# Perceiver layer on one core: causal mask moved from TensorE to VectorE, gate by one matmul, and every engine's order of steps rewritten

## Chip, cores and metric

The kernel runs on 1 core of a Trainium2 chip. The metric is device time in microseconds (us) of one execution, from start to end of the program.

## The reference

For each of 16 batches, x is 128 tokens of width 512 and the context is 2048 rows of width 512, all float32. Three residual layers are computed.

```
x += softmax(layernorm(x) @ ctx^T) @ ctx                      # cross attention, no projections
x += causal attention of layernorm(x): q, k, v through folded weights, 16 heads of 32,
     rotary on half of q and k, scores * 32**-0.5 masked above the diagonal, then @ Wc
x = x + z + sum_e gate_e * (z @ A_e^T) @ B_e^T, z = layernorm(x)   # 2 of 8 experts, chosen by token 0
```

## The kernel before

One batch is worked at a time, but in a software pipeline: while one batch's cross attention runs, the self attention and the experts of the batch before are worked in between. Each engine has a string of letters, and each letter is a step; the helper `in_order` issues FIRST, and then ROUND again and again until all steps are out. SKIP leaves out letters of the first rounds, so that steps of different batches can stand in one round. Steps wait on semaphores for each other, and an engine works strictly in its own order. So the strings are the whole schedule, and a step that is not ready holds everything behind it on its engine.

The context comes in 16 pieces of 128x1024 per batch (eight transposed for the scores, eight plain for the values) through six raw slots, in the order of SyncE's string. ScalarE (`high_part`, H) rounds each piece to its high part (five slots), VectorE or GpSimd (`low_part`, L; four of sixteen on GpSimd) subtracts to get the low part, and TensorE multiplies high x high, high x low and low x high in float32r.

TensorE's letters: Q turns the normed tokens; S is one piece of cross scores (6 matmuls of 512 columns), two pieces fill one of four chunks; T turns a chunk of probabilities (4 transposes); V is one piece of cross values (6 matmuls); n, p (three, 12 matmuls each), r (two) make q, k and v of the self attention; s is `self_scores`; t turns one quarter of the self probabilities, v multiplies it with the values; y and o are the output projection (12 matmuls); f, g, m, e are the expert layer: turn, `gate`, `middle`, `experts_out`; W folds weights at the beginning.

VectorE's: M moves a chunk of scores out of PSUM with its maximum, N is the maximum over the chunks; T and l are low parts of probabilities and queries; s is `self_maxima`, h the low part of a quarter of self probabilities, c sums and divides one quarter of y; X, o, e write residual sums, Q, z, n, f are statistics and norms; m scales the middle of the experts, g and i choose and weigh the experts, r and v work on the rotary and the values. ScalarE's: E exponentiates a chunk, T makes its high part, x is `self_exps`, q and k copy q and k out, and so on. GpSimd takes inverse roots, some low parts, rotary sums. SyncE's: P a context piece, x tokens, E the expert weights (after the gate's choice), O the store.

PSUM has eight banks: two for cross scores (`bank_s`, which also take turned queries and probabilities), one for the cross output (`bank_o`), one for turned tiles (`bank_t`), four for self attention (`bank_b`). Output projection uses `bank_b[2]`, the expert layer `bank_b[3]`. So `self_scores`, which needs all four, waits for `summed`: the last step on VectorE of the batch before.

`self_scores` (L389) first puts the mask into the four banks, one bf16 matmul of identity by mask of 512 columns for each, and adds 16 small float32 matmuls with K = 32 to it (L395; the profile counts 32). `self_maxima` (L718) is one reduction over 128x512 for each of four banks. The gate (L437) is four float32 matmuls of one token column, broadcast to 128 columns, by the router's 8 columns; the profile counts 8 for them.

Between a batch's scores and its values the steps depend on each other one by one: the last S piece, then M and N on VectorE, E on ScalarE, T on TensorE, T on ScalarE and VectorE, then V on TensorE. TensorE's own order there is, before, S s T T T V t, in which S and T, V belong to one batch and s, t to the batch before it.

Of the kernel before, what the change touches and what calls it, by code (L numbers as in the profile page):

```python
# [33 lines left out]

LOW_BY = "dddpdddpdddpdddp"
# [4 lines left out]
    "pe": "QSWSWSSSWSWWSSTWWTVVTWVWVTWVVWWVQVnSppSSSSrSrSSpTTsVTtVVtvtVVTtvVvQvVyVoSSSSnfSgpSppmrSreSsTTVtT"  # L40
          "tVVvt",
    "act": "HHQHHWHWHHWHHWWHETEWEHTHWHETWWTHHWHWWWQHWHnHHrHHrHHqHkHHHEEvTEuETHxxmHTxHmmHxT",
    "dve": "QLzLlLWLMMWQLLWMWMLNWLTLWTWLWTRLTzWWLWWWXlnLaLWrQLLrMLLMMLMNLvLTsssTLhsTLRcLzhhTchccLyLlX",
    "pool": "1LL1LL2Lrr1Lv",
    "sp": "PxPPPPPPPxPPPPPPPPPPPPPPPPPPPPPPPPPPPxPPPPPPPPPPPPPPPPx",
}
SKIP = {
# [5 lines left out]
}  # L53
# [8 lines left out]
ONCE = {"peW": 12, "actW": 14, "dveW": 14, "spP": STREAM.count("w")}  # L62


def in_order(engine, steps):

    taken, skip = dict.fromkeys(steps, 0), dict(SKIP[engine])
    total = {letter: NB * ROUND[engine].count(letter) + ONCE.get(engine + letter, 0) for letter in steps}

    def take(letter):  # L70
        if taken[letter] < total[letter]:
            steps[letter](taken[letter])
            taken[letter] += 1
# [3 lines left out]
    while taken != total:  # L77
        for letter in ROUND[engine]:
            if skip.get(letter, 0):
                skip[letter] -= 1  # L80
            else:
                take(letter)

# [19 lines left out]
def perceiver(nc, x, ctxT, ctx, wdT, up, wc, expA, expB, const_t, ident_t, out):  # L103
    with ExitStack() as stack:
# [45 lines left out]
        ident_b = sb("identity_16", [P, P], BF16)  # L150
        mask_b = sb("mask_16", [P, T], BF16)
# [10 lines left out]
        gt = sb("gate_scratch", [P, 8])  # L162

# [34 lines left out]
        gates_ready = sem("gates_ready")  # L198
        mid_scaled, summed, w_low, powm_set = sem("mid_scaled"), sem("summed"), sem("weights_low"), sem("minus_half_set")
        mask_ready = sem("mask_ready")  # L200
# [15 lines left out]

        every_fourth = lambda ap, j: ap.rearrange("p (g j d) -> p g j d", g=HG, j=4)[:, :, j, :]
# [52 lines left out]
        def tensor(eng):  # L270
# [89 lines left out]
            def project_in(k):  # L360
# [4 lines left out]
                if b:  # L365
                    if j < 2:
                        go.wait_ge(y_moved, 4 * (b - 1) + j + 1)
                    else:
                        go.wait_ge(attended, b)
# [10 lines left out]
            def self_scores(b):  # L380
                go.wait_ge(mask_ready, 2)
# [4 lines left out]
                if b:  # L386
                    go.wait_ge(summed, b)
                for j in range(4):
                    eng.matmul(bank_b[j][:, :].rearrange("p (g t) -> p g t", g=HG), ident_b[:, :],  # L389
                               mask_b[:, :].unsqueeze(1).to_broadcast([P, HG, T]), start=True, stop=False)  # L390
                for g in range(HG):
                    cols = slice(g * T, (g + 1) * T)
                    for j in range(4):
                        rows = slice(j * DH, (j + 1) * DH)
                        last = eng.matmul(bank_b[j][:, cols], qT[rows, cols], kT[rows, cols], start=False,  # L395
                                          stop=g == HG - 1)
# [24 lines left out]
            def project_out(b):  # L421
                go.wait_ge(tok_low, 2 * b + 2)
                go.wait_ge(w_low, 14)
                go.wait_ge(y_moved, 4 * b + 3)
                project(bank_b[2], wc_hi, wc_lo, 0).then_inc(attended_raw, 1)
# [490 lines left out]
```

## Time and profile before

| what | us |
|---|---|
| median of 3 runs | 857.11 (853.14 to 860.74) |
| the profiled execution | 858.95 |
| its span, first to last instruction | 857.2 |
| outside the span | 1.75 |
| TensorE busy (matmuls) | 790.2 |
| VectorE busy | 671.4 |

The span is what the rows below divide. Busy time of TensorE counts overlapping matmuls once; their durations are longer than the distance of their starts, so distances are used where one follows another.

### The profile page before, as it was taken

The page shows a single profiled execution, that of the slowest core. Times are in us where ns is not written, and L with a number is a line of the kernel's source. Part 1 is how long each engine was busy: PE and PEld are TensorE (multiplying, and loading weights), DVE is VectorE, ACT ScalarE, POOL GpSimd, SP SyncE. Part 2 cuts the span into 40 slices and gives each one's busy share as a digit, 9 for nine tenths or more (in the row PEclk, how much of TensorE's full clock was granted, in tenths as well). Part 3 has the DMA queues.
Part 4 walks back from the last instruction along what each step waited for, and adds up shares of the span by engine and source line. Part 5 has one row for each costly group of instructions (what it writes and reads, how often), then busy time and mean ns, then how long its engine had stood idle before and what let it go on. Part 6 is the DMA issues. An engine that isn't in the chain of part 4 may idle for free.

```text
span 857.2 us, 13475 instructions
## 1 busy us (share of the span) xinstructions
PE 790.2 (92%) x4768; PEld 632.8 (74%) x4768; DVE 671.4 (78%) x1329; ACT 520.0 (61%) x959; POOL 291.8 (34%) x165
## 2 busy tenths in 40 slices
PE   4898999998999999999999999999999999999863
PEld 3787767786877787787778777787778787777642
DVE  3557797888889798888888897988888897978342
ACT  3455854848576684948486665849485766747230
POOL 1112434243353524244243535242342535322100
PEclk9989999999999999999999999999999999999865
DMA  8666736455565565765565655656556755560101
GB/s 292 239 228 237 262 136 238 147 185 193 173 239 181 204 200 164 240 194 191 182 246 172 221 174 197 221 171 226 179 210 184 242 190 195 187 206 28 26 13 37
DMA packets 63442, 159.64 MB, mean 186 GB/s; under 512 B 22288, under 2 KB 22544, under 8 KB 63376
## 3 DMA queue, kind: packets, MB, share of 16 engines
q1 hardware_dynamic: 62944, 158.36, 56.1%
q8 instruction: 38, 0.62, 0.3%
q10 hardware_dynamic: 432, 0.43, 0.1%
q14 instruction: 28, 0.23, 0.1%
HBM read 154.57 MB, written 4.19 MB: 185 GB/s over the span
## 4 chain that ended last, share of the span: by engine, by line
PE 71%; DVE 14%; issue 7%; ACT 4%; DMA 3%; SPq 1%; POOL 0%; ACTq 0%; POOLq 0%; DVEq 0%
PE bank_cross_out L335 6%; PE bank_cross_out L338 6%; PE bank_cross_out L336 6%; PE bank_scores L312 6%; PE bank_scores L309 5%; PE bank_scores L310 5%; PE bank_self L282 5%; PE bank_self L275 5%; PE bank_self L284 4%; DVE ctx_low L613 4%; PE bank_self L283 4%; PE bank_scores L275 4%; PE bank_self L349 3%; DVE stats L599 3%; PE bank_transposed L275 2%
## 5 line engine op out<-in xcount | busy, mean ns | idle before, releaser
L469 ACT ACTIVATE ctx_high<-ctx_raw 128x1024 fp32r<-128x1024 f32 x256 | 263.4, 1073 | 78.4 <-PE bank_scores L312 38.1
L824 POOL TENSOR_TENSOR ctx_low<-ctx_raw,ctx_high 128x1024 fp32r<-128x1024 f32 x64 | 172.8, 2699 | 306.6 <-ACT ctx_high L469 306.6
L613 DVE TENSOR_TENSOR ctx_low<-ctx_raw,ctx_high 128x1024 fp32r<-128x1024 f32 x192 | 245.4, 1282 | 12.2 <-ACT ctx_high L469 12.0
L309 PE MATMUL bank_scores<-ctx_high,cross_qT_high 128*128 128x512 f32 x256 | 111.2, 434 | 1.4 <-DVE cross_qT_low L630 1.4
L335 PE MATMUL bank_cross_out<-ctx_high,cross_probT_high 128*128 128x512 f32 x256 | 110.2, 430 | 0.7 <-DVE cross_probT_low L655 0.7
L312 PE MATMUL bank_scores<-ctx_low,cross_qT_high 128*128 128x512 f32 x256 | 103.5, 404 | 2.8 <-DVE ctx_low L613 2.8
L840 POOL TENSOR_TENSOR qk_roped<-qk_roped,rope_scratch 128x256 f32<-128x256 f32 x32 | 49.1, 1533 | 156.2 <-DVE qk_roped L704 156.2
L310 PE MATMUL bank_scores<-ctx_high,cross_qT_low 128*128 128x512 f32 x256 | 101.8, 398 | 0.0
L338 PE MATMUL bank_cross_out<-ctx_low,cross_probT_high 128*128 128x512 f32 x256 | 101.4, 396 | 0.0
L336 PE MATMUL bank_cross_out<-ctx_high,cross_probT_low 128*128 128x512 f32 x256 | 100.5, 393 | 0.0
L818 POOL TENSOR_TENSOR stats<-stats,minus_half 128x1 f32<-128x1 f32 x48 | 53.0, 1105 | 71.6 <-DVE stats L603 71.6
L282 PE MATMUL bank_self<-wqkv_high,tokensT_high 128*128 128x512 f32 x192 | 77.1, 402 | 0.0
L551 ACT ACTIVATE self_scores<-bank_self,self_max 128x128 f32<-128x128 f32 x256 | 74.1, 434 | 3.4 <-DVE self_max L718 3.4
L284 PE MATMUL bank_self<-wqkv_high,tokensT_low 128*128 128x512 f32 x192 | 75.6, 394 | 0.0
L283 PE MATMUL bank_self<-wqkv_low,tokensT_high 128*128 128x512 f32 x192 | 75.4, 393 | 0.0
L312 PEld LDWEIGHTS bank_scores<-ctx_low,cross_qT_high 128*128 128x128 f32 x256 | 49.1, 192 | 20.5 <-DVE ctx_low L613 9.0
L309 PEld LDWEIGHTS bank_scores<-ctx_high,cross_qT_high 128*128 128x128 f32 x256 | 49.3, 193 | 12.9 <-issue 3.6
L310 PEld LDWEIGHTS bank_scores<-ctx_high,cross_qT_low 128*128 128x128 f32 x256 | 49.4, 193 | 12.3 <-issue 3.6
L718 DVE TENSOR_REDUCE self_max<-bank_self 128x4 f32<-128x512 f32 x64 | 43.4, 684 | 18.0 <-PE bank_self L395 18.0
L338 PEld LDWEIGHTS bank_cross_out<-ctx_low,cross_probT_high 128*128 128x128 f32 x256 | 48.3, 189 | 11.0
L275 PE MATMUL bank_scores<-identity,cross_prob 128*128 128x128 f32 x256 | 41.1, 284 | 14.4 <-DVE cross_probT_low L655 10.4
L335 PEld LDWEIGHTS bank_cross_out<-ctx_high,cross_probT_high 128*128 128x128 f32 x256 | 48.7, 190 | 7.3 <-DVE cross_probT_low L655 0.9
(105 smaller groups left out, 1487.2 us busy)
## 6 DMA issues: line engine op xcount, KB each, us to landing
ctx_raw<-ctxT SPq DMA_DIRECT2D x128, 512.0 KB, 4.3
ctx_raw<-ctxN SPq DMA_DIRECT2D x128, 512.0 KB, 4.6
ctx_raw<-wdT SPq DMA_DIRECT2D x12, 512.0 KB, 4.3
x_in<-x SPq DMA_DIRECT2D x16, 256.0 KB, 4.9
expert_A<-expA SPq DMA_DIRECT2D x32, 128.0 KB, 2.6
expert_B<-expB SPq DMA_DIRECT2D x32, 128.0 KB, 2.9
out<-x_normed_third SPq DMA_DIRECT2D x16, 256.0 KB, 4.2
ctx_raw<-wc SPq DMA_DIRECT2D x2, 512.0 KB, 3.9
```

Source lines behind the costliest of these rows:

```text
L275: last = eng.transpose(bank[:, i * P:(i + 1) * P], tile, ident[:, :])
L282: eng.matmul(bank[:, :], sh, wh, start=c == 0, stop=False)
L284: last = eng.matmul(bank[:, :], sl, wh, start=False, stop=c == KD - 1)
L309: eng.matmul(bank, qh, th, start=kk == 0, stop=False)
L310: eng.matmul(bank, ql, th, start=False, stop=False)
L312: last = eng.matmul(bank, qh, tl, start=False, stop=kk == 3)
L335: eng.matmul(bank_o[:, :], ph, vh, start=g == 0 and tile == 0, stop=False)
L336: eng.matmul(bank_o[:, :], pl, vh, start=False, stop=False)
L338: last = eng.matmul(bank_o[:, :], ph, vl, start=False, stop=g == NCH - 1 and tile == 3)
L469: eng.activation(hi[:, n % SPLIT, :], raw[:, slot, :], ACT.Copy).then_inc(ctx_high, 1)
L613: eng.tensor_tensor(lo[:, n % SPLIT, :], raw[:, C_PLACE[n] % RAW, :], f32(hi[:, n % SPLIT, :]), ALU.subtract).then_inc(low_dve, 1)
L824: eng.tensor_tensor(lo[:, n % SPLIT, :], raw[:, C_PLACE[n] % RAW, :], f32(hi[:, n % SPLIT, :]), ALU.subtract).then_inc(low_pool, 1)
```

## The change

The mask leaves TensorE. ScalarE copies q with the negative scale, so that the scores are negated; the mask constant is +1e30 above the diagonal instead of -1e30. VectorE adds the mask to each 128x128 block of scores in place in PSUM and takes the minimum in the same instruction (16 instructions per batch where there were 4); the exponential then has scale -1. The casts of mask and identity to bf16 go away. The gate's product of token 0 with the router's weights is taken on VectorE (a multiplication of 32 elements and a sum to 8), and TensorE sums over the partitions with one float32 matmul by ones. For the last two batches the output projection goes to `bank_s[0]` and the expert layer to `bank_s[1]`. A new TensorE step D makes eight transposes of the identity into a bank that nothing reads: eleven before and within the first batch, eight within the last. All strings are new, and a LAST string is added for each engine, which writes out the rest (from batch 14 on for TensorE, from 8 to 12 on for others).

```diff
+WIDE = NB - 2
+WARM, WARM_EARLY = 19, 11
 FIRST = {
-    "pe": "QSWSWSSSWSWWSSTWWTVVTWVWVTWVVWWVQVnSppSSSSrSrSSpTTsVTtVVtvtVVTtvVvQvVyVoSSSSnfSgpSppmrSreSsTTVtT"
-          "tVVvt",
+    "pe": "DDDDDQDWSSWWSSSSSSWDWTWTWVVWWTVWTWVWVVQDVVDDDSnSSpSSpSprrSSsTTtVTtVVtvVtTVvvvVQVyVSoSSSnfSpgpSpr"
+          "mSerSsTTVtVTvttV",
...
 ROUND = {
-    "pe": "eSsTTTVtVtVvTvtVVtvVQvVyVoSSSSnfSgppSpmSrr",
-    "act": "TETxxHEmmxTxmHHTmHHQyHHHHnfHHHgrrHHvqkuHHEE",
-    "dve": "NsTsTsLsLRhhcTchLThccLylLXoLMnfLaLgirLMQLrLLMmvezM",
-    "pool": "LLvLL23r1r",
-    "sp": "PPPPOPPPPPxEPPPPPPP",
+    "pe": "QvVyVSoSSSnfSpgppSSmrreSsTTVtVTtvVVtvTtVVv",
+    "act": "nHfHrgHrHHvqHukHEETExxTmxEHmTxHmTHmHHQHyHHH",
+    "dve": "mLLeMNssTssLzhTcLhTcLhThccLlLyRXLonMfLaGLLgQrMLirMv",
+    "pool": "rLvLL23rL1",
+    "sp": "PPPxPPPEPPPOPPPPPPP",
 }
+ROUNDS = 12
+LAST = {
...
+    "pe": "QvVVySoSSnSfSgppSpmrrSeSsTtTTVVtVvVtTtVvvVvQVVySSSonSSSpfpgSpSrrmeTsTTVVtVVTvtVQtvvtVvVyVSSoSSnf"
+          "pSgppSmrSSreTsVTttTVtvVVvtTVvVvVyVonDpprfpgrsDtttvtvmvvDyeoDfgDDDDme",
...
+out_bank = lambda b: bank_s[0] if b >= WIDE else bank_b[2]
+expert_bank = lambda b: bank_s[1] if b >= WIDE else bank_b[3]
...
             def self_scores(b):
-                for j in range(4):
-                    eng.matmul(bank_b[j][:, :].rearrange("p (g t) -> p g t", g=HG), ident_b[:, :],
-                               mask_b[:, :].unsqueeze(1).to_broadcast([P, HG, T]), start=True, stop=False)
...
             def gate(b):
-                for c in range(KD):
-                    last = eng.matmul(bank_b[3][:, 0:E], tT3[:, c * P:c * P + 1].to_broadcast([P, P]),
-                                      wr[:, c * E:(c + 1) * E], start=c == 0, stop=c == KD - 1)
+                go.wait_ge(gate_products, b + 1)
+                eng.matmul(expert_bank(b)[:, 0:E], ones[:, :], gsum[:, :], start=True, stop=True).then_inc(gate_logits, 1)
...
+            def keep_busy(k):
+                go.wait_ge(ident_landed, 16)
+                if k >= WARM_EARLY:
+                    go.wait_ge(crossed, NB)
+                for _ in range(2):
+                    transpose4((bank_t if k < WARM_EARLY else bank_o)[:, :], [ident[:, :]] * 4)
...
             def self_maxima(k):
-                eng.tensor_reduce(smax[:, j, :], bank_b[j][:, :].rearrange("p (g t) -> p g t", g=HG), AX.X, ALU.max,
-                                  negate=True).then_inc(self_max, 1)
+                for g in range(HG):
+                    scores = bank_b[j][:, g * T:(g + 1) * T]
+                    last = eng.tensor_tensor_reduce(scores, scores, mask, 1.0, -MASK, ALU.add, ALU.min,
+                                                    smax[:, j, g:g + 1])
+                last.then_inc(self_max, 1)
...
+            def gate_product(b):
+                token0 = tT3[:, :].rearrange("p (c t) -> p c t", c=KD)[:, :, 0]
+                go.wait_ge(third_copied, b + 1)
+                step(eng.tensor_tensor(gprod[:, :, :], token0.unsqueeze(1).to_broadcast([P, E, KD]),
+                                       wr.rearrange("p (c e) -> p e c", c=KD), ALU.mult))
+                last_step()
+                eng.tensor_reduce(gsum[:, :], gprod[:, :, :], AX.X, ALU.add).then_inc(gate_products, 1)
```

## Rows read from the trace of the kernel before

**Rows 1.** The page, part 1: busy time of each engine over the span.
```profile
PE 790.2 (92%) x4768; PEld 632.8 (74%) x4768; DVE 671.4 (78%) x1329; ACT 520.0 (61%) x959; POOL 291.8 (34%) x165
```

**Rows 2.** Stretches cut at starts of L395: window, busy and count by engine, clock, DMA.
```profile
98.90:150.70 51.80, 47.83 (x279) 37.17 (x278) 45.30 (x82) 29.82 (x53) 20.06 (x12) 0.97 0.56 188
533.60:581.00 47.40, 46.32 (x287) 37.12 (x286) 40.67 (x83) 31.74 (x60) 18.80 (x11) 1.00 0.60 199
772.10:815.60 43.50, 38.34 (x235) 29.89 (x234) 25.68 (x60) 19.22 (x46) 8.95 (x8) 0.92 0.08 22
815.60:857.20 41.60, 20.58 (x119) 14.49 (x118) 14.44 (x37) 7.91 (x23) 0.55 (x1) 0.62 0.09 24
```

**Rows 3.** Timeline, all engines, one middle batch: start, duration, engine, instruction.
```profile
532.36 0.39 PE L312 MATMUL bank_scores<-ctx_low,cross_qT_high 128*128 128x512 f32 x1
...
532.59 1.04 PE L389 MATMUL bank_self<-mask,identity 128*128 128x512 bf16 x4
...
532.79 0.69 DVE L637 TENSOR_SCALAR_CACHE_REDUCE cross_prob<-bank_scores 128x512 f32<-128x512 f32 x1 [0.25 <-PE bank_scores L312]
...
533.56 1.17 PE L395 MATMUL bank_self<-kT,qT 32*128 32x128 f32 x32
533.81 0.71 ACT L483 ACTIVATE cross_prob<-cross_prob,cross_neg_max 128x512 f32<-128x512 f32 x1
...
534.66 1.36 PE L275 MATMUL bank_scores<-identity,cross_prob 128*128 128x128 f32 x8
...
535.98 0.69 DVE L655 TENSOR_TENSOR cross_probT_low<-bank_scores,cross_probT_high 128x512 fp32r<-128x512 f32 x1 [0.49 <-ACT cross_probT_high L492]
...
536.82 0.63 PE L275 MATMUL bank_scores<-identity,cross_prob 128*128 128x128 f32 x4 [0.80 <-DVE cross_probT_low L655]
...
537.21 0.47 PE L335 MATMUL bank_cross_out<-ctx_high,cross_probT_high 128*128 128x512 f32 x1
```

**Rows 4.** Timeline of PE: the gate matmuls of one middle batch and what follows.
```profile
516.72 0.95 PE L437 MATMUL bank_self<-constants,ffn_tokensT 128*128 128x8 f32 x8
517.52 0.47 PE L282 MATMUL bank_self<-wqkv_high,tokensT_high 128*128 128x512 f32 x1
```

**Rows 5.** Timeline of DVE: starts of instructions that follow one another with no wait.
```profile
511.91 0.68 DVE L637 TENSOR_SCALAR_CACHE_REDUCE cross_prob<-bank_scores 128x512 f32<-128x512 f32 x1
512.52 0.08 DVE L637 DVE_READ_ACCUMULATOR cross_prob<-bank_scores 128x1 f32 x1
...
520.99 0.49 DVE L702 TENSOR_TENSOR rope_scratch<-bank_self,constants 128x128 f32<-128x128 f32 x2 [1.14 <-ACT qk_roped L519]
521.39 0.41 DVE L704 TENSOR_TENSOR qk_roped<-bank_self,constants 128x256 f32<-128x256 f32 x1
...
537.79 0.68 DVE L718 TENSOR_REDUCE self_max<-bank_self 128x4 f32<-128x512 f32 x1
538.38 1.22 DVE L613 TENSOR_TENSOR ctx_low<-ctx_raw,ctx_high 128x1024 fp32r<-128x1024 f32 x1
```

**Rows 6.** Busy time by stretch, where the granted clock is low.
```profile
42.00:50.20 8.20, 8.20 (x44) 7.72 (x43) 3.50 (x5) 5.47 (x11) 0.31 (x1) 0.60 0.71 240
797.70:804.40 6.70, 6.01 (x20) 4.93 (x21) 2.37 (x10) 1.08 (x3) 0.00 (x0) 0.52 0.09 21
824.00:857.20 33.20, 15.51 (x56) 10.35 (x54) 8.92 (x25) 2.17 (x5) 0.55 (x1) 0.55 0.09 24
```

**Rows 7.** Timeline of PE: first and last stretch.
```profile
22.14 0.63 PE L312 MATMUL bank_scores<-ctx_low,cross_qT_high 128*128 128x512 f32 x1
...
41.46 0.66 PE L275 MATMUL bank_scores<-identity,cross_prob 128*128 128x128 f32 x4 [2.84 <-ACT cross_prob L483]
...
74.16 1.01 PE L275 MATMUL bank_transposed<-identity,x_normed 128*128 128x128 f32 x4 [3.19 <-DVE x_normed L607]
...
796.69 0.66 PE L275 MATMUL bank_transposed<-identity,x_normed 128*128 128x128 f32 x4 [2.39 <-DVE x_normed L607]
...
849.37 2.07 PE L445 MATMUL bank_self<-ffn_tokensT,expert_A 128*128 128x128 f32 x8 [6.91 <-DMA expert_B<-expB]
```

More of the change, by code:

```diff
@@ L65, in in_order @@
+ONCE = {"peW": 12, "actW": 14, "dveW": 14, "spP": STREAM.count("w"), "peD": WARM}
 def in_order(engine, steps):
     taken, skip = dict.fromkeys(steps, 0), dict(SKIP[engine])
-    total = {letter: NB * ROUND[engine].count(letter) + ONCE.get(engine + letter, 0) for letter in steps}
     def take(letter):
-        if taken[letter] < total[letter]:
-            steps[letter](taken[letter])
-            taken[letter] += 1
+        steps[letter](taken[letter])
+        taken[letter] += 1
     for letter in FIRST[engine]:
@@ L76, in in_order @@
         take(letter)
-    while taken != total:
+    for _ in range(ROUNDS):
         for letter in ROUND[engine]:
@@ L82, in in_order @@
                 take(letter)
+    for letter in LAST[engine]:
+        take(letter)
+    for letter in steps:
+        assert taken[letter] == NB * ROUND[engine].count(letter) + ONCE.get(engine + letter, 0), (engine, letter)
 def low_count(n, by):
@@ L162, in perceiver @@
         gt = sb("gate_scratch", [P, 8])
+        gprod = sb("gate_products", [P, E, KD])
+        gsum = sb("gate_channel_sums", [P, E])
+        ones = sb("ones", [P, P])
         bank_s = [ps(f"bank_scores{i}", [P, 512]) for i in range(2)]
@@ L367, in project_in @@
                         go.wait_ge(y_moved, 4 * (b - 1) + j + 1)
+                    elif b > WIDE:
+                        go.wait_ge(y_moved, 4 * (b - 1) + 3)
                     else:
@@ L385, in self_scores @@
                 go.wait_ge(v_rest, b + 1)
[L386 removed]
+                if b > WIDE:
+                    go.wait_ge(y_moved, 4 * b)
+                elif b:
                     go.wait_ge(summed, b)
[L388 to L390 removed]
                 for g in range(HG):
@@ L394, in self_scores @@
                         rows = slice(j * DH, (j + 1) * DH)
-                        last = eng.matmul(bank_b[j][:, cols], qT[rows, cols], kT[rows, cols], start=False,
-                                          stop=g == HG - 1)
+                        last = eng.matmul(bank_b[j][:, cols], qT[rows, cols], kT[rows, cols], start=True, stop=True)
                 last.then_inc(self_scored, 1)
@@ L423, in project_out @@
                 go.wait_ge(w_low, 14)
-                go.wait_ge(y_moved, 4 * b + 3)
-                project(bank_b[2], wc_hi, wc_lo, 0).then_inc(attended_raw, 1)
+                if b >= WIDE:
+                    go.wait_ge(probT_low, 4 * NB)
+                    if b > WIDE:
+                        go.wait_ge(attended, b)
+                else:
+                    go.wait_ge(y_moved, 4 * b + 3)
+                project(out_bank(b), wc_hi, wc_lo, 0).then_inc(attended_raw, 1)
             def turn_third(b):
@@ L444, in middle @@
                 for c in range(KD):
-                    last = eng.matmul(bank_b[3][:, 0:T], ya[:, c, :], tT3[:, c * P:(c + 1) * P],
+                    last = eng.matmul(expert_bank(b)[:, 0:T], ya[:, c, :], tT3[:, c * P:(c + 1) * P],
                                       start=c == 0, stop=c == KD - 1)
@@ L450, in experts_out @@
                 go.wait_ge(mid_scaled, b + 1)
-                eng.matmul(bank_b[3][:, :], midT[:, :], yb[:, :], start=True, stop=True).then_inc(ffn_raw, 1)
-            in_order("pe", {"Q": query, "S": score_piece, "T": turn_prob, "V": value_piece, "W": fold,
+                eng.matmul(expert_bank(b)[:, :], midT[:, :], yb[:, :], start=True, stop=True).then_inc(ffn_raw, 1)
+            def keep_busy(k):
[4 more added lines that the diff above has]
+                    transpose4((bank_t if k < WARM_EARLY else bank_o)[:, :], [ident[:, :]] * 4)
+            in_order("pe", {"D": keep_busy, "Q": query, "S": score_piece, "T": turn_prob, "V": value_piece, "W": fold,
                             "n": turn_normed, "p": project_in, "r": turn_roped, "s": self_scores, "t": turn_self,
@@ L550, in self_exps @@
                     cols = slice(g * T, (g + 1) * T)
-                    last = eng.activation(sc[:, j % 2, cols], bank_b[j][:, cols], ACT.Exp, bias=smax[:, j, g:g + 1])
+                    last = eng.activation(sc[:, j % 2, cols], bank_b[j][:, cols], ACT.Exp, bias=smax[:, j, g:g + 1],
+                                          scale=-1.0)
                 last.then_inc(self_exp, 1)
@@ L805, in vector @@
                              "h": self_low, "c": combine, "y": y_low, "o": attend, "f": third_norm,
-                             "g": gate, "i": gate_shares, "m": scale_middle, "e": sum_out})
+                             "G": gate_product, "g": gate, "i": gate_shares, "m": scale_middle, "e": sum_out})
         def gpsimd(eng):
@@ L904 @@
             np.cos(angle), np.sin(angle) * sign,
-            np.where(np.tril(np.ones((T, T), bool)), 0.0, MASK).astype(np.float32),
+            np.where(np.tril(np.ones((T, T), bool)), 0.0, -MASK).astype(np.float32),
             np.stack([np.arange(P) >= R, np.arange(P) < R], axis=1).astype(np.float32),
```

53 lines of the change are left out of this document (30 added, 23 removed), and 10 rows, old and new, of the table SKIP.

## The prediction, made before the changed kernel was run

> **What bounds the kernel now.** I read the busy shares first, then the span cut by batch, then the waits and the timeline inside one batch. TensorE is busy 92% of the span, VectorE 78% [rows 1]. Cut at the start of each batch's score matmuls, a middle batch takes 47.4 us, of which TensorE is busy 46.3 and VectorE 40.7 [rows 2]. So the middle is TensorE's, and the reader is to see how little is open there: 1.1 us, of which one wait has 0.80 [rows 3]. From the first batch's scores (98.9) to those of batch 14 (772.1, the start of the third stretch in rows 2) are 673.2 us; fourteen times 47.4 are 663.6, so some 9.6 are start-up loss, 4.4 of it in the first interval of 51.8, where TensorE idles 4.0 [rows 2]. The ends are looser: before 98.9, 43.5 us from batch 14 to 15, and 41.6 behind, with TensorE busy 20.6 and the clock at 0.62 [rows 2].
>
> The rows that decide the case are those of the stretch between scores and values. The last S matmul of a batch starts at 532.36, and the next thing could start at 532.59. From there: M starts on VectorE at 532.79, E on ScalarE at 533.81, lasts 0.71 and has its sum read out, and T starts on TensorE at 534.66; its low part is made at 535.98 and lasts 0.69; at 536.82 TensorE goes on [rows 3]. In these 4.23 us TensorE had the four mask matmuls (532.59 to 533.56, 0.97), the score matmuls of the other batch (1.10), two T, and the wait of 0.80.
>
> **The mask, on TensorE.** 16 x 0.97 = 15.5 us of work go. But T started right when E was through, not when TensorE was free: E and its read-out end at about 534.6, T starts at 534.66 [rows 3]. The new order is S s T T V t: the same chain, and V needs the same low part that the third T waited for. Without the mask TensorE waits 0.97 longer before T; V can start at 4.23 after S. Before it started at 4.62, but with the third T done (537.21 against 536.82, 0.39), and that T now comes later. So -0.97 + 0.97 - 0.39 + 0.39: I take 0 for a middle batch. Bounds: 0, and -0.97 if E should come that much sooner.
>
> **The gate.** Eight counted matmuls take 0.80 (516.72 to 517.52), 0.10 each [rows 4]; two stay: -0.60 per batch, in a stretch where TensorE never waits. Bounds: 0 (if VectorE's product comes late) and -0.70.
>
> **The mask, on VectorE.** Sixteen instructions of 128x128 replace four reductions of 512. A reduction occupies 0.59 (537.79 to 538.38, though it lasts 0.68) [rows 5]. No tensor_tensor_reduce is in the trace. From below: 128 elements at the rate of 512 in 0.59 are 0.15. Nearest: two products of 128x128 from PSUM occupy 0.40 together (520.99 to 521.39), 0.20 each; and the accumulator's read-out starts 0.61 behind its instruction and seems to run beside the next [rows 5]. From above: no overlap, 0.29 (0.49 less 0.20) and 0.08 for the read-out, 0.37. I take 0.25, nearest to the pair: a bank costs 1.0 where it was 0.59, +1.6 per batch, and product and sum of the gate +0.4. VectorE goes from 40.7 to 42.7 of 47.6: 90%.
>
> The row says that small instructions overlap: the second of the pair starts while the first still runs. The Trainium skill ("VectorE: DVE Perf Modes", section "The DRAIN you can't avoid") says that the next operation does not start until the pipe is empty, and its section on the TRN2 errata advises tiles of 512 and more, because each small one pays the fixed part anew. By that rule, the new maxima would cost their full duration. It is the rule that speaks against this change, and the third rival below is its mechanism, priced from rows; this trace's pair speaks against the rule (0.20, not 0.29).
>
> **VectorE's new order.** Between M of the third chunk and M of the fourth it was "m v e z M", and is "v m L L e M". m needs TensorE's middle step, which ends about r, r, e and S before the end of S: 0.39 + 0.39 + 0.46 (two passes of 512 columns at 0.23, 532.36 to 532.59 [rows 3]) + 1.38 = 2.6 us. So m runs from -2.4; then two L of 1.13 (1.22 less the overlap of 0.09 [rows 5]) and e of 0.60: M starts at +0.7 where it was +0.2. All of the chain behind it moves: +0.5 per batch. Behind M two maxima (1.0 each, from +2.0 on) stand before the low part of T, whose high part is there at 3.9: +0.1. Further on, T1's low part is due at 9.4 (4.0 + 0.6 + 2.0 + L 1.1 + z 0.5 + h 0.6 + T 0.6) and TensorE wants it at 9.2: +0.2. Sum for a middle batch: -0.6 + 0.5 + 0.1 + 0.2 = +0.2, and 14 x 0.2 = +3. Bounds per batch: -0.6 (the new order is never late) and +2.1 (third rival). If one L less should stand before M, the 0.5 goes.
>
> **Start-up between batches.** Of the 9.6 us I let the new orders win 3; bounds 0 and 8.
>
> **The head.** Until 24.5 TensorE runs at half rate (matmuls of 512 last 0.63 at 22.14, 0.39 later [rows 7, 3]), though the clock's record shows nothing there. It waits 2.84 at 41.46, and the 8.2 us behind it run at 0.60; it waits 3.19 at 74.16, and is slow for some 3.7 us after [rows 6, 7]. D now stands at these places. First: 10.6 us at half rate hold 5.3 too many; but five D are ten times four transposes, 3.9 us at full (0.39 each) and 7.8 at half, from the landing of the identity on, and may hold up the first Q; I take 3 (bounds 5 and -2). Second: 8.2 x 0.40 = 3.3, and part of the wait is filled by folds: 4 of 6.1. Third: 2, one S piece put before n. Sum -9; bounds -3 and -13. The casts of mask and identity, and their wait for the constants, go from VectorE's head: counted in it. SyncE's and GpSimd's new orders I cost at 0: raw pieces come six ahead, GpSimd is busy 34% [rows 1].
>
> **Batch 14 to 15.** n waits 2.39 at 796.69 because the statistics behind o stand before it on VectorE; now "X n a o": -2.3. From 797.7 to 804.4 the clock is 0.52 [rows 6]; with D and a shorter gap 6.7 x 0.48 = 3.2. Turn, gate and e of batch 14 no longer stand before p and s, because they have their own banks: -2.2. Sum -7.7; bounds -2 and -10.
>
> **Behind the last scores.** 33.2 us run at 0.55 with 15.5 busy [rows 6], nearly all of it serial: at full clock half of that, 7 us, would go. D covers the gaps, but 8 x 0.78 us of it are little against 17.7 us of idle time; I let two thirds come, -4.8. Bounds 0 and -8. The 6.91 of waiting for expert weights [rows 7] stays, and hides the four last D even at half clock.
>
> **Sum.** 858.95 + 3 - 3 - 9 - 7.7 - 4.8 = 837.5 against the profiled execution. The median of the runs is 1.8 below it: 835.5.
>
> **Rivals.** (2) *TensorE's work simply comes off:* the chain moves with it, and mask, gate and the wait of 0.80 all go, 2.37 per batch; against the forecast 14 x 2.57 = 36 less: 800. For it: TensorE at 98% in the middle. Against: T starts the moment E ends [rows 3], and S and s are neighbours in the new order too.
> (3) *The maxima don't overlap, and it gets slower:* at 0.37 a bank costs 1.48, 0.48 more than I take; four of them stand before T1's low part, so 4 x 0.48 = 1.9 per batch, 27 in all: 862. At 0.41 it would be 871. It decides from 0.35 on, where 14 x 4 x 4 x 0.10 = 22 eat the gain at the ends. For it: a read in PSUM, a write to the same place and an accumulator in one instruction, 256 times. Against: the pair of rows 5.
> (4) *The clock is not held:* D costs its own time, the rate stays low; half of the 21.5 at the ends goes: 846.
>
> **Chances.** Forecast 0.55 (823 to 846 alone), (2) 0.12, (3) 0.13, (4) 0.20. The range goes from 814, which a VectorE that is never late and the better ends would give, to 858, between the fourth and the third. Within 1% (about what a measurement of this kernel can tell from no change) is 848.5 to 865.7: faster has the forecast, (2) and two thirds of (4), 0.80; slower 0.06, the upper part of (3); 0.14 between.
>
> **What the profile after would show.** Right: score matmuls of middle batches 47.0 to 48.2 apart; TensorE waiting about 1 us before T for E and about 1 before V, though the mask is gone; the instruction at L718's place some 0.2 to 0.3 apart; VectorE busy 88 to 92% of a middle batch; full rate before 20 us. Wrong: middle batches under 46.5 (then something reached E sooner or stands between S and T), or over 49 (then VectorE is the bound); or ends as long as before, with a clock at 0.6.

## The result, and the profile after

The changed kernel takes 832.56 us (median of 4 runs, 831.78 to 832.98), the kernel before 858.92 beside it (4 runs, 853.14 to 864.46): a ratio of 0.969, interval 0.963 to 0.976. The prediction was 835.5. The profiled execution of after took 832.61, with a span of 830.8 where it was 857.2: 26.4 less.

The page of after, part 1 (busy time of each engine), answers to [rows 1].

```profile
PE 775.5 (93%) x4760; PEld 625.5 (75%) x4760; DVE 701.9 (84%) x1807; ACT 520.9 (63%) x959; POOL 256.8 (31%) x166
```

TensorE has 14.7 us less of work, VectorE 30.5 more. Cut where the score matmuls of a batch start (L416 now), the stretches answer to [rows 2]: the first batch's, a middle one's, one near the end, and the two behind it. Columns: window, its length, busy time and count of PE, PEld, DVE, ACT, POOL, granted clock, DMA share, GB/s.

```profile
84.20:132.00 47.80, 45.46 (x277) 36.12 (x276) 44.33 (x113) 32.09 (x60) 16.08 (x10) 1.00 0.52 180
514.90:562.40 47.50, 45.36 (x283) 36.12 (x279) 42.77 (x113) 30.95 (x59) 16.70 (x11) 1.00 0.62 200
707.50:757.50 50.00, 45.85 (x282) 36.14 (x280) 40.75 (x108) 31.20 (x61) 18.87 (x11) 1.00 0.50 174
757.50:793.20 35.70, 32.93 (x222) 25.91 (x221) 25.81 (x83) 17.90 (x42) 6.63 (x6) 1.00 0.11 38
793.20:830.80 37.60, 22.85 (x178) 17.51 (x178) 17.88 (x75) 8.17 (x25) 1.68 (x2) 0.88 0.15 43
```

| stretch | before | after | difference | predicted |
|---|---|---|---|---|
| start to the first batch's scores | 98.9 | 84.2 | -14.7 | -9 |
| from there to those of batch 14 | 673.2 | 673.3 | +0.1 | 0 (+3 and -3) |
| batch 14 to 15 | 43.5 | 35.7 | -7.8 | -7.7 |
| behind the last scores | 41.6 | 37.6 | -4.0 | -4.8 |

The sum of the differences is -26.4. The middle, 79% of the span before, gave nothing, though TensorE lost 0.96 us of busy time per batch (46.32 to 45.36): its idle time rose by the same, from 1.1 to 2.1. Where it went shows in the timeline of the stretch of [rows 3], here in a batch whose clock is full (it falls only behind the last of these rows):

```profile
465.02 0.39 PE L333 MATMUL bank_scores<-ctx_low,cross_qT_high 128*128 128x512 f32 x1
...
465.47 0.68 DVE L670 TENSOR_SCALAR_CACHE_REDUCE cross_prob<-bank_scores 128x512 f32<-128x512 f32 x1
...
465.70 1.17 PE L416 MATMUL bank_self<-kT,qT 32*128 32x128 f32 x32 [0.29 <-DVE x_normed_third L843]
...
466.39 0.72 ACT L515 ACTIVATE cross_prob<-cross_prob,cross_neg_max 128x512 f32<-128x512 f32 x1 [2.00 <-DVE cross_neg_max L675]
...
467.11 0.71 ACT L515 ACTIVATE cross_prob<-cross_prob,cross_neg_max 128x512 f32<-128x512 f32 x1
467.15 0.14 DVE L754 DVE_READ_ACCUMULATOR2_ANT self_max<- 128x1 f32 x1
467.15 0.33 DVE L754 CUSTOM_DVE_ANT_0 bank_self<-bank_self,constants 128x128 f32<-128x128 f32 x1
...
467.25 1.36 PE L296 MATMUL bank_scores<-identity,cross_prob 128*128 128x128 f32 x8 [0.38 <-ACT cross_prob L515]
467.39 0.14 DVE L754 DVE_READ_ACCUMULATOR2_ANT self_max<- 128x1 f32 x1
467.39 0.33 DVE L754 CUSTOM_DVE_ANT_0 bank_self<-bank_self,constants 128x128 f32<-128x128 f32 x1
...
468.88 0.69 DVE L688 TENSOR_TENSOR cross_probT_low<-bank_scores,cross_probT_high 128x512 fp32r<-128x512 f32 x1
...
469.63 0.58 PE L356 MATMUL bank_cross_out<-ctx_high,cross_probT_high 128*128 128x512 f32 x1 [1.01 <-DVE cross_probT_low L688]
```

Counted from the last S matmul, T starts at 2.23 (before: 2.30) and V at 4.61 (4.85, with one T more in front). T starts when the first E (466.39) and its read-out are through, as before. The mask's 0.97 is gone from TensorE and stands there as waits: 0.29 before s, 0.38 before T, 1.01 before V, 1.68 together where it was 0.80. I had expected about 1 before T; a part of it stands before s, which now waits for VectorE's e (`x_normed_third`).

The waits of TensorE over the whole span, after (waited for: us in total, times, longest):

```profile
PE bank_cross_out L356 <- DVE cross_probT_low L688: 11.5, 13, 1.0
PE bank_scores L296 <- ACT cross_prob L515: 8.2, 16, 0.8
...
PE bank_transposed L296 <- DMA identity<-ident_t: 4.7, 1, 4.7
```

The first two lines are the chain: V waits 1.0 in most batches, and T 0.4 to 0.8. The third is the start.

And the head, TensorE's timeline; it answers to the 22.14 row of [rows 7]:

```profile
4.74 6.70 PE L296 MATMUL bank_transposed<-identity 128*128 128x128 f32 x40 [4.74 <-DMA identity<-ident_t]
11.27 0.60 PE L296 MATMUL bank_scores<-identity,x_normed_first 128*128 128x128 f32 x4
11.71 1.04 PE L296 MATMUL bank_transposed<-identity 128*128 128x128 f32 x8
...
14.29 0.48 PE L330 MATMUL bank_scores<-ctx_high,cross_qT_high 128*128 128x512 f32 x1
14.61 0.39 PE L331 MATMUL bank_scores<-ctx_high,cross_qT_low 128*128 128x512 f32 x1
```

Five D fill the time before the first Q, which is nearly where it was (11.27; before, TensorE's first wait ended at 11.4). The first matmul of 512 columns lasts 0.48 and the next ones 0.39, the full rate, where it was 0.63 until some 24 us. The waits of 2.84 and 3.19 of [rows 7] don't exist any more. In the first 84.2 us TensorE waits 4.7 and 0.7, and before the same table had 11.4, 3.2, 2.8, 1.4 and 0.6 for its 98.9.

### The profile page after: what moved, and what is told of

It reads as the page before. It is cut to its first block, busy times and chain, and to the rows that moved or that the text cites. A ratio compares the mean times of both kernels' runs of the same rounds, so it can differ in the third digit from the quotient of the medians.

```text
span 830.8 us, 13934 instructions
## 1 busy us (share of the span) xinstructions
PE 775.5 (93%) x4760; PEld 625.5 (75%) x4760; DVE 701.9 (84%) x1807; ACT 520.9 (63%) x959; POOL 256.8 (31%) x166
## 4 chain that ended last, share of the span: by engine, by line
PE 50%; DVE 31%; issue 7%; ACT 6%; DMA 4%; SPq 2%; POOL 0%; DVEq 0%; POOLq 0%; ACTq 0%
DVE ctx_low L646 10%; PE bank_self L303 5%; PE bank_self L305 5%; PE bank_self L304 5%; PE bank_scores L333 4%; PE bank_cross_out L356 4%; PE bank_scores L330 4%; PE bank_scores L331 4%; PE bank_cross_out L359 4%; PE bank_cross_out L357 3%; DVE bank_self L754 3%; PE bank_transposed L296 2%; PE bank_self L296 2%; DMA ctx_raw<-ctxN 2%; PE bank_scores L296 2%
## 5 line engine op out<-in xcount | busy, mean ns | idle before, releaser
L501 ACT ACTIVATE ctx_high<-ctx_raw 128x1024 fp32r<-128x1024 f32 x256 | 268.5, 1070 | 75.4 <-PE bank_scores L333 43.5
L868 POOL TENSOR_TENSOR ctx_low<-ctx_raw,ctx_high 128x1024 fp32r<-128x1024 f32 x64 | 169.5, 2648 | 332.6 <-ACT ctx_high L501 332.6
L646 DVE TENSOR_TENSOR ctx_low<-ctx_raw,ctx_high 128x1024 fp32r<-128x1024 f32 x192 | 239.4, 1261 | 19.0 <-ACT ctx_high L501 19.0
L356 PE MATMUL bank_cross_out<-ctx_high,cross_probT_high 128*128 128x512 f32 x256 | 111.3, 435 | 11.7 <-DVE cross_probT_low L688 11.5
L330 PE MATMUL bank_scores<-ctx_high,cross_qT_high 128*128 128x512 f32 x256 | 106.7, 417 | 0.1
L333 PE MATMUL bank_scores<-ctx_low,cross_qT_high 128*128 128x512 f32 x256 | 101.3, 396 | 0.6
L331 PE MATMUL bank_scores<-ctx_high,cross_qT_low 128*128 128x512 f32 x256 | 99.9, 390 | 0.0
L754 DVE CUSTOM_DVE_ANT_0 bank_self<-bank_self,constants 128x128 f32<-128x128 f32 x256 | 65.3, 331 | 7.6 <-PE bank_self L416 7.6
L862 POOL TENSOR_TENSOR stats<-stats,minus_half 128x1 f32<-128x1 f32 x48 | 43.4, 903 | 78.4 <-DVE stats L636 78.4
L544 ACT ACTIVATE tokensT_high<-bank_transposed 128x512 fp32r<-128x512 f32 x16 | 9.6, 598 | 89.8 <-PE bank_transposed L296 89.8
L884 POOL TENSOR_TENSOR qk_roped<-qk_roped,rope_scratch 128x256 f32<-128x256 f32 x32 | 25.5, 796 | 127.5 <-DVE qk_roped L737 127.5
```

Of the source, the lines that this page charges most:

```text
L330: eng.matmul(bank, qh, th, start=kk == 0, stop=False)
L331: eng.matmul(bank, ql, th, start=False, stop=False)
L333: last = eng.matmul(bank, qh, tl, start=False, stop=kk == 3)
L356: eng.matmul(bank_o[:, :], ph, vh, start=g == 0 and tile == 0, stop=False)
L501: eng.activation(hi[:, n % SPLIT, :], raw[:, slot, :], ACT.Copy).then_inc(ctx_high, 1)
L646: eng.tensor_tensor(lo[:, n % SPLIT, :], raw[:, C_PLACE[n] % RAW, :], f32(hi[:, n % SPLIT, :]), ALU.subtract).then_inc(low_dve, 1)
```

## The experiments

Ratios are against the kernel before, run beside them. "Middle" is the time from the first batch's score matmuls to those of batch 14.

**e1: the kernel before, mask matmuls left out.** It leaves out the causal mask.

```diff
-                for j in range(4):
-                    eng.matmul(bank_b[j]..., ident_b[:, :], mask_b..., start=True, stop=False)
-                        last = eng.matmul(..., start=False, stop=g == HG - 1)
+                        last = eng.matmul(..., start=True, stop=True)
```

> The kernel before with the four mask matmuls of each batch left out (no causal mask is applied) and nothing else changed; 16 x 0.97 = 15.5 us of TensorE work go. My theory, that the middle hangs on the chain from the last S over M, N, E to T: score matmuls of middle batches stay 47.2 to 47.5 apart, TensorE waits 0.97 longer in front of T for E, and the whole changes by 0 to -3 us (the last batch has its own 1.0 on the path). The rival, that TensorE's work simply comes off: middle batches 46.4 to 46.5 apart and 14 to 16 us less in all.

Measured: 862.16 us (857.87 to 874.02), ratio 1.002 (0.997 to 1.006). Nine of the middle batches come every 47.4 to 47.6, as with the mask; two take 49.0 and 48.9, each with a fall of the clock that the profiled execution of before doesn't have there. TensorE's wait for E before T, in e1 and below it in the kernel before:

```profile
PE bank_scores L275 <- ACT cross_prob L479: 14.2, 15, 2.8
```

```profile
PE bank_scores L275 <- ACT cross_prob L483: 3.3, 2, 2.8
```

15.5 us of TensorE work come off, 10.9 of it stand there as waits for E, and the time doesn't move: the mask stood in the shadow of M and E.

**e2: after, with the mask on TensorE and one reduction per bank again.** The other edits stay; the two casts to bf16 and the signs of q, of the mask and of the exponential are as before again.

```diff
+                for j in range(4):
+                    eng.matmul(bank_b[j]..., ident_b[:, :], mask_b..., start=True, stop=False)
-                        last = eng.matmul(..., start=True, stop=True)
+                        last = eng.matmul(..., start=False, stop=g == HG - 1)
...
-                for g in range(HG):
-                    last = eng.tensor_tensor_reduce(scores, scores, mask, 1.0, -MASK, ALU.add, ALU.min, smax...)
+                eng.tensor_reduce(smax[:, j, :], ..., AX.X, ALU.max, negate=True)
```

> The changed kernel with only the mask put back: four bf16 mask matmuls per batch on TensorE, one reduction per bank on VectorE; strings, D, banks and gate as changed. My theory: the 0.97 per batch goes into waits that are there anyway, and VectorE gets 1.6 per batch back, so 830 to 836, within 0.5% of the changed kernel; it may even win some, because V's wait of 1.0 becomes shorter and the clock does not fall behind it. The rival (mask matmuls cost what they last): 832.6 + 15 = 848. So what the change won would be order, D and banks, not the mask.

Measured: 830.08 (828.12 to 831.99), ratio 0.964 (0.959 to 0.969), middle 671.8, most batches 47.0 to 47.9 apart. The part that names the change, the mask on VectorE, brings nothing: with the mask left on TensorE the new kernel is at least as fast (830.1 against 832.6). This window of e2 is one middle batch; VectorE is busy 41.22 of it where after has 42.77.

```profile
466.90:513.80 46.90, 45.47 (x275) 35.94 (x277) 41.22 (x84) 31.93 (x59) 14.29 (x10) 1.00 0.63 199
```

**e3: after without the idle transposes D.**

```diff
-    "pe": "DDDDDQDWSSWWSSSSSSWDWTWTWVVWW...
+    "pe": "QWSSWWSSSSSSWWTWTWVVWW...
...
```

> The changed kernel without its 19 D steps, all else the same. If D keeps the clock up as I priced it (3 + 3 or 4 + 2 at the head, 3.2 + 4.8 at the end, less what the orders give), it is 10 to 16 us slower, 843 to 849, with the granted clock near 0.6 behind the waits near 30, 62 and from 800 on, and the first S matmuls at half rate until some 20 us. If D only fills waits and the orders did it, it is within 3 us of 832.6.

Measured: 835.89 (834.05 to 837.62), ratio 0.971 (0.966 to 0.976). Nineteen D are worth 3.3 us, not 10 to 16: in the profiled executions, which are 5.0 apart, 2.7 of it lie in the head (first scores at 86.9) and 2.5 behind the last scores (40.2). The head's part can't be read from this pair alone: e4, e5 and e7, whose heads are those of after, reach the first scores at 85.9, 86.2 and 86.3 where after has 84.2. So D is worth 0.6 to 2.7 us in the head, and the rest, 12.0 of 14.7 in this pair, comes without it. Nor are the casts that left VectorE's head behind it: e2, e6 and e10, which have them again, reach the first scores at 85.8, 86.0 and 87.2. What remains is the new order. The head of e3, with no D:

```profile
9.37 1.08 PE L296 MATMUL bank_scores<-identity,x_normed_first 128*128 128x128 f32 x4 [9.37 <-DVE x_normed_first L640]
...
17.59 0.63 PE L330 MATMUL bank_scores<-ctx_high,cross_qT_high 128*128 128x512 f32 x1
18.02 0.46 PE L331 MATMUL bank_scores<-ctx_high,cross_qT_low 128*128 128x512 f32 x1
18.32 0.40 PE L333 MATMUL bank_scores<-ctx_low,cross_qT_high 128*128 128x512 f32 x1
```

Q starts 1.9 earlier without D, and the rate doubles at 18 instead of before 14.29: what D buys in rate it partly pays back in place. Behind it the clock never falls in e3's head, as in after's; the waits of 2.84 and 3.19, behind which it fell before, are gone in both.

**e4: after, with one reduction per bank and no mask at all.** It leaves out the causal mask.

```diff
-                    last = eng.tensor_tensor_reduce(scores, scores, mask, 1.0, -MASK, ALU.add, ALU.min, smax...)
+                eng.tensor_reduce(smax[:, j, :], ..., AX.X, ALU.min)
```

> The changed kernel with one plain minimum reduction per bank instead of four masked ones: the mask is left out altogether, VectorE has 1.6 us less per batch, TensorE the same. My forecast put 0.1 + 0.2 of each batch on the slower maxima: 3 to 5 us less, plus what the clock loses behind the wait in front of V (it falls to 0.5 in four middle batches, some 2 us each): 822 to 830. If VectorE were the bound of the middle, 14 x 1.6 = 22 us would go: 810. If nothing waits for it: 832.

Measured: 823.54 (820.49 to 824.68), ratio 0.956 (0.951 to 0.961), middle 665.1, most batches 46.6 to 47.0 apart. So after is 9 us longer with the sixteen small instructions. Not all of it is their place: the clock falls four times in the middle of after and once in that of e4. Against e7 below, which has them and one fall, e4's middle is 3.8 shorter. The wait before V has 0.7 where after has 1.0:

```profile
PE bank_scores L296 <- ACT cross_prob L515: 9.2, 16, 1.4
PE bank_cross_out L356 <- DVE cross_probT_low L688: 8.7, 13, 0.7
```

Beside e2 it says what the mask costs in the new kernel by either engine: 830.1 with 0.97 us per batch on TensorE, 832.6 with 1.6 on VectorE, 823.5 with neither. In the kernel before the same matmuls cost nothing (e1); in the new order they cost 6.5 by the medians and 6.7 by the middles (671.8 against 665.1, with one fall of the clock in each). Why the new order doesn't hide them wholly wasn't tried.

**e5 and e6: another order between S and V.** I tried to fill the waits: T before s, e behind S. e5 is after with it, e6 is e2 with it.

```diff
-    "pe": "QvVyVSoSSSnfSpgppSSmrreSsTTVtVTtvVVtvTtVVv",
+    "pe": "QvVyVSoSSSnfSpgppSSmrrSeTTsVVtTtVVvtvTtVVv",
-    "act": "nHfHrgHrHHvqHukHEETExxTmxEHmTxHmTHmHHQHyHHH",
+    "act": "nHfHrgHrHHvqHukHEETETxxmEHxmTxHmTHmHHQHyHHH",
-    "dve": "mLLeMNssTssLzhTcLhTcLhThccLlLyRXLonMfLaGLLgQrMLirMv",
+    "dve": "mLLMNeTssTssLzhcLhTcLhThccLlLyRXLonMfLaGLLgQrMLirMv",
```

> The changed kernel with another order in the middle batches: TensorE m r r S e T T s V V instead of m r r e S s T T V, so that the last S comes before e, and the score matmuls stand between T and V, inside the chain M, N, E, T; VectorE takes M and N ahead of e, and ScalarE, VectorE and TensorE's later letters follow. The work is the same. My theory: TensorE's waits before s, T and V (0.3 + 0.4 + 1.0 per batch in the profile of the changed kernel, and the clock lost behind them) mostly go: middle batches 46.0 to 46.6 apart, and with 12 of 14 batches in this order 815 to 822 in all. The rival, VectorE as the bound (43 of 47.5 us busy): the waits come back elsewhere, 828 to 836.

> The kernel e2 (mask matmuls back on TensorE, plain reductions on VectorE) with the order of e5. The chain of 4.2 us now holds e, two T, mask and scores: 0.8 + 0.8 + 0.97 + 1.1 = 3.7. If the mask is free while it lies in a wait, it costs again once the wait is filled: slower than e5 by up to 14 x 0.5 = 7 us; but VectorE has 1.6 us less per batch, which e4 showed to be worth some 0.6. So 812 to 824, within 5 us of e5. If VectorE bounds e5, this one is clearly faster.

Measured: 876.41 (874.84 to 877.70) and 877.98 (875.47 to 879.87), ratios 1.024 (1.022 to 1.027) and 1.026 (1.023 to 1.030). Both missed by over 50 us. s and V do start with hardly a wait in e5 (V: 2.5 us in all where it was 11.5). The time is lost further on; TensorE's waits in e5:

```profile
PE bank_self L431 <- DVE self_probT_low L761: 29.9, 17, 2.6
PE bank_scores L296 <- ACT cross_prob L515: 20.4, 16, 1.7
```

The first had 2.2 in after (5 times), the second 8.2. e6 has the mask on TensorE and less on VectorE, and is no faster: not VectorE's load but the order makes it slow. Which of the three strings does it wasn't separated. It shows how little slack each string has: one wait filled, two longer ones opened.

**e7: after, the product of the gate's shares with a scalar operand.** VectorE's busy time held a surprise: this product of 128x1, which lasts 0.16 before, lasts 0.98 in the middle of its spread in after.

```diff
-                eng.tensor_tensor(gt[:, 5:6], gt[:, 4:5], gt[:, 3:4], ALU.mult)
+                eng.tensor_scalar(gt[:, 5:6], gt[:, 4:5], gt[:, 3:4], None, ALU.mult)
```

> The changed kernel with one instruction changed: the last product of the gate's shares (128x1) is a tensor_scalar with a pointer scalar in place of a tensor_tensor. In the profile of the changed kernel it lasts 1.0 us on the mean where it lasted 0.16 before, and the one looked at ends when GpSimd's low part ends. If that is two engines at one port and a second tensor input is what waits, it is back at 0.16 to 0.2, VectorE is 13 us less busy. For the whole I expect 0 to -3 us, because behind it VectorE waits 0.8 for ScalarE's v part anyway; if VectorE were the bound of the middle it would be -10.

Measured: 830.77 (828.65 to 835.32), ratio 0.973 (0.970 to 0.977). The line's own view, first in after, then in e7 (duration in ns: least, median, most):

```profile
L831 DVE TENSOR_TENSOR gate_scratch<-gate_scratch x16: 159/980/2315, 124.3 to 818.6; 128x1 f32<-128x1 f32 x16
```

```profile
L831 DVE TENSOR_SCALAR gate_scratch<-gate_scratch x16: 214/215/215, 126.4 to 815.5; 128x1 f32<-128x1 f32 x16
```

The long durations are gone, and with them some 12 us of VectorE's busy time; the whole moves by 1.8, within what the runs of e7 differ. TensorE's waits stay as they were (V 11.4 in all, T 8.1), so the product isn't on the path. The profiled executions are 4.0 apart, with 4.4 less in the middle; there the clock falls once in e7 and four times in after. What it had waited for stands in the timelines of GpSimd and VectorE in after:

```profile
456.19 3.38 POOL L868 TENSOR_TENSOR ctx_low<-ctx_raw,ctx_high 128x1024 fp32r<-128x1024 f32 x1
```

```profile
457.79 1.80 DVE L831 TENSOR_TENSOR gate_scratch<-gate_scratch 128x1 f32<-128x1 f32 x1
```

GpSimd's low part ends at 459.57, VectorE's product at 459.59. Both have two inputs in SBUF.

**e8: the kernel before, with the new gate only.** Product and sum on VectorE are those of the change, as a step G.

```diff
-                for c in range(KD):
-                    last = eng.matmul(bank_b[3][:, 0:E], tT3[...].to_broadcast([P, P]), wr[...], ...)
+                go.wait_ge(gate_products, b + 1)
+                eng.matmul(bank_b[3][:, 0:E], ones[:, :], gsum[:, :], start=True, stop=True)
...
-    "dve": "NsTsTsLsLRhhcTchLThccLylLXoLMnfLaLgirLMQLrLLMmvezM",
+    "dve": "NsTsTsLsLRhhcTchLThccLylLXoLMnfLaGLgirLMQLrLLMmvezM",
```

> The kernel before with the new gate alone (product and sum on VectorE, one matmul with ones). My theory: 0.6 per batch off TensorE in a stretch where it never waits: middle batches 46.8 to 47.0 apart, 8 to 10 us less in all. The rival: VectorE's two more steps in front of the gate make TensorE wait, no change.

Measured: 880.02 (878.99 to 881.71), ratio 1.030 (1.027 to 1.033). Less work for TensorE and 23 us more time. Its largest wait, with the same line of the kernel before below it:

```profile
PE bank_self L452 <- DVE midT L802: 21.5, 12, 2.0
```

```profile
PE bank_self L451 <- DVE midT L790: 5.5, 4, 2.0
```

m on VectorE stands behind a low part, and that one has changed. The kernel before, VectorE and GpSimd:

```profile
527.80 1.42 DVE L613 TENSOR_TENSOR ctx_low<-ctx_raw,ctx_high 128x1024 fp32r<-128x1024 f32 x1 [0.25 <-ACT ctx_high L469]
...
528.11 3.35 POOL L824 TENSOR_TENSOR ctx_low<-ctx_raw,ctx_high 128x1024 fp32r<-128x1024 f32 x1
```

e8, the same place one batch on the clock further:

```profile
537.78 2.38 POOL L836 TENSOR_TENSOR ctx_low<-ctx_raw,ctx_high 128x1024 fp32r<-128x1024 f32 x1
...
538.39 2.86 DVE L614 TENSOR_TENSOR ctx_low<-ctx_raw,ctx_high 128x1024 fp32r<-128x1024 f32 x1 [1.16 <-ACT ctx_high L470]
```

Before, VectorE's starts first and lasts 1.42, and GpSimd's takes 0.97 longer than its 2.38. In e8 GpSimd's starts first, 0.61 ahead, and VectorE's takes 2.86 in place of 1.22: until 1.09 after GpSimd's end at 540.16. The one that starts first shuts the other out. It isn't this batch alone: in the last twelve batches of e8 ten of these low parts last 2.36 to 3.22, where before eleven have 1.23 to 1.76 and one 3.19.

**e9: e8, and GpSimd waits at that place until VectorE's low part is made.**

```diff
             def low_part(k):
...
                 go.wait_ge(ctx_high, n + 1)
+                if n % NPB == 7 and n >= 3 * NPB:
+                    go.wait_ge(low_dve, low_count(n + 3, "d"))
```

> The kernel of e8 (the kernel before with the new gate only), and from the third batch on GpSimd's low part of the eighth piece of a batch waits until VectorE has made its low part of the eleventh, so that VectorE's goes first, as it did in the kernel before. Theory: what made e8 23 us slower is that GpSimd's started 0.6 us ahead of VectorE's and shut it out for its whole length (VectorE's then lasts 2.86 in place of 1.22). Then VectorE's lasts 1.2 to 1.4 again in every batch, e on TensorE waits under 0.5 us each time, the middle batches come every 46.8 to 47.4, and the whole is 845 to 853 us. Rival: the piece of the context that comes later (its rounding to the high part waited 2.99 for its transfer, where it was 2.08) is what delays m and e: then VectorE's low part is short again, but e still waits, and the time stays at 870 to 882. A third way: GpSimd's low part, now later, is late itself for TensorE: 855 to 870, with TensorE waiting on GpSimd.

Measured: 853.00 us (847.36 to 857.62), ratio 0.993 (0.989 to 0.998): 27 below e8 by one added wait on an engine that is busy a third of the time. From the fourth batch on, where the wait is, every low part on VectorE lasts about 1.22 (two before it last 1.38 and 2.93), and GpSimd's starts behind VectorE's:

```profile
568.77 1.23 DVE L614 TENSOR_TENSOR ctx_low<-ctx_raw,ctx_high 128x1024 fp32r<-128x1024 f32 x1 [0.62 <-ACT ctx_high L470]
```

```profile
570.14 2.38 POOL L838 TENSOR_TENSOR ctx_low<-ctx_raw,ctx_high 128x1024 fp32r<-128x1024 f32 x1 [1.40 <-DVE ctx_low L614]
```

The wait for m falls from 21.5 to 3.8, and the middle takes 671.2 where e8 had 696.3: 25.1 of the 27. The first theory holds. The rival (the late transfer) falls, since nothing but the wait on GpSimd was added: ScalarE waits for those transfers in e9 as in e8 (41.7 and 42.4 us in all).

**e10: e2 and e7 together.** On top of e2:

```diff
-                eng.tensor_tensor(gt[:, 5:6], gt[:, 4:5], gt[:, 3:4], ALU.mult)
+                eng.tensor_scalar(gt[:, 5:6], gt[:, 4:5], gt[:, 3:4], None, ALU.mult)
```

> The kernel of e2 (after, with the mask by TensorE and the maxima of before) with e7's edit too, the product of the shares as an instruction with one tensor and a scalar operand. The two edits touch different stretches: e2 took 2.5 us off the median of after (1.5 off its middle) and e7 1.8. Theory that both are small and add: 826 to 829 us, middle batches 47.0 to 47.4 apart. Rival, that either is within the spread of runs or that both took the same wait away (the falls of the clock in the middle, of which both kernels had fewer): 829.5 to 833.

Measured: 832.01 (831.17 to 834.30), ratio 0.969 (0.961 to 0.977). The small gains of e2 and e7 don't add; the rival holds: either is within the spread of runs. No version that computes everything beats after by more than these runs can tell.

## Why the prediction was right

The total came out by a mechanism that holds at the ends and by errors that cancel in the middle. The ends gave 26.5 where I had 21.5; the middle gave nothing, as forecast, but several of the terms that I had added up for it are not the measured ones.

**The mask on TensorE: 0.** Right for the order of before (e1), and the reason given holds too: T starts when E is through, in after as well. In the new order it is not quite 0: beside a kernel with no mask at all, the mask matmuls cost 6.5 of their 15.5 us (e2, e4). That moving them away gains nothing is the doing of the maxima, which take 9.0 on VectorE by the medians.

**The gate: -0.60 per batch.** Mis-sized. In the kernel before, from the last S matmul ahead of the gate to the second p matmul behind it are 1.35 us (516.49 to 517.84); in e9 they are 0.97. One float32 matmul by ones still costs 0.42 with the gap ahead of it, so the edit frees 0.38. Nor did it come through: e9's middle is 2.0 below that of the kernel before, 14 x 0.38 would be 5.3. And alone it can cost 23 us (e8), in a way that I had not thought of.

**The maxima: 0.25 apiece.** Right: most start 0.24 to 0.25 apart while each lasts 0.33, and their read-outs of 0.14 run beside the next. That is what decided against the third rival. The Trainium skill ("VectorE: DVE Perf Modes", section "The DRAIN you can't avoid") says that the next operation waits for the pipe to empty, and adds that one which isn't held starts earlier. These rows show the second case: sixteen instructions that each start before the one ahead has ended. For their place I gave them 0.3 per batch (0.1 behind M, 0.2 further on). That is what the middles of e7 and e4 say, 3.8 for 14 batches at equal falls of the clock. Against after itself it is 0.6 (from 673.3 to 665.1); the rest of that goes with the three more falls, on which I had put nothing.

**VectorE's new order: +0.5 for "m L L e M".** Wrong: it is 0 there. M starts 0.45 after the last S matmul's start, as before (0.43). I let S take 1.38 behind e; it takes 1.78 (463.47 to 465.25), and the two L and e fit in ahead. What it does cost is the 0.29 that s waits for e, within the wait for E. This error and those on the gate and on the clock have opposite signs, and so the middle batch came out at 46.9 to 47.8 (expected 47.6) in eight of the first twelve. That is luck, and not the sum.

**Start-up between batches: -3.** The first two intervals went from 51.8 and 50.5 to 47.8 and 47.4: 7.1 won. It was given back: the intervals behind batches 12 and 13 take 50.8 and 50.0 (47.4 and 48.7 before), where the LAST strings are worked and no longer ROUND (no run has another order there), and in four middle batches the clock falls for a moment. The kernel before has that in one of them. Such a stretch in after:

```profile
467.00:475.00 8.00, 6.68 (x29) 5.20 (x30) 7.26 (x37) 6.43 (x19) 1.78 (x2) 0.79 0.74 251
```

It begins behind the wait of 1.01 before V. Before, the longest wait there was 0.80 and the second T filled the rest. I had counted the waits' time, not what they may do to the clock. That the fall comes from these waits is argued from their place alone: e7 has the same waits before s, T and V in every batch and one fall in place of four, and e10 has the wait of 1.0 and none, so the wait by itself doesn't decide it.

**The head: -9.** This is the step that failed most, by 5.7, and its reasoning more than its size: I had put nearly all of it on D holding the clock. e3 shows that -12.0 come without D, and at most -2.7 with it. The size, too, leans on one execution of each kernel: the kernels with the head of before reach the first scores at 93.4 to 98.9, those with the head of after at 84.2 to 86.3, so some 11 us is what the two groups' middles are apart. What the order did is take away the waits of 2.84 and 3.19, where TensorE has scores and folds at hand now; in no kernel with this head does the clock fall ahead of the first scores.

**Batch 14 to 15: -7.7, behind the last scores: -4.8.** The sizes are right, -7.8 and -4.0. Of my reasons for the first one has no part: 3.2 of it was for a clock that D and a shorter gap were to hold, and it needs no D (35.7 without them in e3). What the order and what the other banks give there, no run tells apart. In the second the four last D, 3.69 us, stand in the wait for expert weights, of which 3.12 remain where it was 6.91, and the clock there is 0.88 on the mean where it was 0.62; that is worth 2.5 by e3.

**The rivals.** (2) falls with e1: TensorE's work did not simply come off, and 832.6 is far from its 800. (3) falls with the 0.25. (4) was half right: D holds less than I gave it, and the time fell all the same.

## What to carry to other kernels

Work that comes off the busiest engine is worth nothing where a chain through other engines sets the distance: put the timeline of the chain beside the work first, and leave the work out once as a test (e1), before moving it. In an order written by hand, the ends (first and last batches) are where a bound of 92% leaves something to win, and winning it by removing waits beats covering them with idle work. And a small edit that shifts two engines by half a microsecond can flip who goes first at a shared resource; where an unexplained loss of some per cent follows a harmless edit, look for an instruction that lasts twice its usual time.

## What the hardware showed that I had not expected

VectorE and GpSimd shut each other out when both work on instructions with two inputs in SBUF. VectorE's 128x1024 subtraction lasts 1.22 alone and 2.86 behind GpSimd's (e8); GpSimd's lasts 2.38 alone and 3.35 behind VectorE's (before); a product of 128x1 lasts 0.16 alone and up to 2.32 (after), and with a scalar operand in its place never over 0.22 (e7). The profile books all this as busy time, not as waiting, so VectorE's busy share is too high by it: by 12 us in after for the product alone, and its low parts have some 11 more. The Trainium skill ("SBUF — State Buffer", section "SBUF: two separate sides") says that the two share one pair of ports, which whoever starts first holds for its whole instruction; these traces agree in the main (e8's subtraction ends 1.09 after GpSimd's, nearly its whole 1.22), though the one that starts first isn't left quite alone: VectorE's lasts 1.42 in the kernel before. e9 shows what the order of arrival is worth: 27 us, 25 of them in the middle.

The clock's falls are not reproducible from the waits alone. The heads of the kernel before and of e9 have the same waits (3.2 and 2.8 among them), yet the clock falls at 42 to 50 in the one and not in the other, and e9's first scores come 5.5 us earlier (93.4). So of the 12.0 us that come without D in the head, against one execution of the kernel before, up to 5.5 may be such luck of that execution; in e1 and e8, whose heads are the same too, the first scores came at 97.5 and 97.3. Part of the 1.5% by which runs of the kernel before differ may be this; that was not tried.
